# Whole-row masks beside the weights, raw weight matrices by batch, and a first group done plainly with a quarter of it between two units

**Profiler page.** The page is one execution under the profiler, slowest core; times in us unless marked ns, Lnnn a source line. Parts: engine busy times, 40 slices in busy tenths (PEclk is TensorE's granted clock), DMA queues, the critical chain, the costliest instruction groups (busy, mean ns, idle before and its releaser), DMA issues.

```text
span 70.1 us, 1552 instructions
## 1 busy us (share of the span) xinstructions
PE 62.1 (89%) x670; PEld 57.2 (82%) x670; DVE 48.5 (69%) x34; ACT 50.9 (73%) x42; POOL 10.4 (15%) x18
## 2 busy tenths in 40 slices
PE   3939999966898999999999997799999999999920
PEld 1135989756677999999999996799999999999910
DVE  2207089964966999993994999999999995070110
ACT  0703568753789999999999999999979995003720
POOL 5400595099421000000000000000000000000000
PEclk9999999999999999999999999999999999999999
DMA  0799999999900004979999979999959428837293
GB/s 0 183 354 425 418 439 425 421 407 421 397 37 0 0 0 89 383 292 393 306 376 400 271 290 390 358 325 325 386 215 411 187 86 362 341 124 294 96 377 134
DMA packets 5046, 19.52 MB, mean 278 GB/s; under 512 B 560, under 2 KB 1200, under 8 KB 4016
## 3 DMA queue, kind: packets, MB, share of 16 engines
q1 hardware_dynamic: 4464, 19.01, 71.2%
q10 hardware_dynamic: 576, 0.43, 2.1%
HBM read 11.04 MB, written 8.39 MB: 277 GB/s over the span
## 4 chain that ended last, share of the span: by engine, by line
PE 81%; DMA 5%; issue 4%; ACT 2%; DVE 2%; POOL 1%; POOLq 1%
PE slots L354 21%; PE slots L355 20%; PE slots L356 20%; PE slots L306 11%; DMA few_masks<-in_few 5%; PE slots L300 3%; PE slots L418 3%; PE slots L398 2%; DVE w_raw L558 2%; ACT w_raw L473 1%; PE slots L403 1%; ACT weights L502 1%; POOL weights L271 1%; POOLq L57 0%; POOLq L269 0%
## 5 line engine op out<-in xcount | busy, mean ns | idle before, releaser
L354 PE MATMUL slots<-x_hi,w_hi 128*128 128x256 f32 x120 | 34.2, 285 | 0.9 <-issue 0.9
L355 PE MATMUL slots<-x_lo,w_hi 128*128 128x256 f32 x120 | 33.6, 280 | 0.0
L356 PE MATMUL slots<-x_hi,w_lo 128*128 128x256 f32 x120 | 33.4, 278 | 0.0
L354 PEld LDWEIGHTS slots<-x_hi,w_hi 128*128 128x128 f32 x120 | 22.5, 188 | 1.2 <-issue 1.1
L355 PEld LDWEIGHTS slots<-x_lo,w_hi 128*128 128x128 f32 x120 | 22.6, 188 | 0.0
L356 PEld LDWEIGHTS slots<-x_hi,w_lo 128*128 128x128 f32 x120 | 22.6, 188 | 0.0
L540 DVE TENSOR_TENSOR w_lo<-w_raw,w_hi 128x2048 fp32r<-128x2048 f32 (+1 forms) x9 | 17.3, 1928 | 1.2 <-ACT w_hi L452 1.2
L531 DVE TENSOR_TENSOR x_lo<-x_ring,x_hi 128x2048 fp32r<-128x2048 f32 (+1 forms) x8 | 16.2, 2020 | 2.3 <-ACT x_hi L446 2.2
L461 ACT ACTIVATE weights<-slots,smalls 128x1024 f32<-128x1024 f32 x12 | 13.0, 1120 | 5.5 <-PE slots L356 5.5
L452 ACT CAST w_hi<-w_raw 128x2048 fp32r<-128x2048 f32 (+1 forms) x9 | 14.5, 1623 | 0.2 <-DVE w_raw L558 0.2
L446 ACT CAST x_hi<-x_ring 128x2048 fp32r<-128x2048 f32 (+1 forms) x8 | 13.6, 1696 | 0.5 <-DMA x_ring<-in_x 0.5
(11 more groups left out here) (26 smaller groups left out, 18.2 us busy)
## 6 DMA issues: line engine op xcount, KB each, us to landing
x_ring<-in_x SPq DMA_DIRECT2D x8, 1024.0 KB, 9.3
out<-weights SPq DMA_DIRECT2D x15, 512.0 KB, 3.8
weights<-in_weight SPq DMA_DIRECT2D x3, 512.0 KB, 6.4
weights<-in_weight SPq DMA_DIRECT2D x2, 256.0 KB, 4.2
x_ring<-in_mask SPq DMA_DIRECT2D x1, 256.0 KB, 4.1
out<-weights SPq DMA_DIRECT2D x1, 256.0 KB, 2.4
masks_off<-in_mask_off ACTq DMA_DIRECT2D x1, 128.0 KB, 4.9
out<-weights SPq DMA_DIRECT2D x1, 128.0 KB, 2.4
```

The source lines that it names most:

```text
L354: nc.tensor.matmul(dst, wh, xh, start=(k == 0), stop=False)
L355: nc.tensor.matmul(dst, wh, xl, start=False, stop=False)
L356: last = nc.tensor.matmul(dst, wl, xh, start=False, stop=(k == KC - 1))
```

**Starting point.**

| what | before |
|---|---|
| time, median of 3 runs | 71.5 us (71.32 to 71.78) |
| profiled execution: its own time, and its span | 71.93 us, 70.1 us |
| TensorE, VectorE, ScalarE, GpSimd busy | 89%, 69%, 73%, 15% |
| TensorE in the chain of waits | 81% |
| wait for the few masks, until | 4.72 us |
| spreading matmuls on TensorE (L398) | 4.72 to 6.38 us |
| first instruction of unit 0 on TensorE (L300) | 6.85 us |
| last matmul of the chain ends | 67.1 us |
| bytes moved, mean rate | 19.52 MB, 278 GB/s |

**Task.**

```python
# x (32, 256, 256), cond (32, 8), weight (8, 256, 256), mask (256, 256), bias (256,)
masked_w = weight * mask[None, :, :]
w_bot = jnp.einsum('bg,got->bot', cond, masked_w)
out = x + (jnp.einsum('bnt,bot->bno', x, w_bot) + bias)
```

**Patch.** Each pair of units gets its weights and its masks of the diagonal side in one transfer of whole rows (`masked`, 512 KB) into the last two buffers of the x ring, and the other side's weights in one of 256 KB. The spreading by TensorE and ScalarE is gone; VectorE (pair 0) and GpSimd (pairs 1 to 3) multiply in two halves each. `w_raw` is laid out by batch, so that plain matmuls read it in place and GpSimd gathers nothing. All of group 0 is plain; a quarter of it (two batches, the first half of the output channels) runs between units 5 and 6, where ScalarE and VectorE also split the first pieces of group 1's matrices. Group 0 of x is loaded in two halves, PSUM slots are renumbered, and nine warming matmuls replace five and a filler. (Empty lines are left out of the diff, and "..." marks what else is.)

```diff
-WARM = 5
-FILL = 1
-PLAIN = 2
-PARTS = 2
+EARLY = 6
+WARM = 9
 AT_BIAS = B * RT
-SMALL = AT_BIAS + HO
-def conditional_residual(nc, x, small, weight, few, mask, mask_off, out):
+AT_MASKS = AT_BIAS + HO
+SMALL = AT_MASKS + SIDES * SPAN
...
-        w_raw = sb("w_raw", [P, RUNS, B, RT])
+        w_raw = sb("w_raw", [P, B, KC * O])
...
+        def staged(j):
+            return x_ring[:, XS - 2 + j // 2, (j % 2) * SLOT:(j % 2 + 1) * SLOT]
...
+        pieces = ((0, NB // 2, 0), (NB // 2, NB, 0), (0, NB, 1))
+        def raw_part(g, lo=0, hi=NB, h=None):
+            v = w_raw[:, NB * g + lo:NB * g + hi, :]
+            return v if h is None else v.rearrange("p b (k o) -> p b k o", k=KC)[:, :, :, h * P:(h + 1) * P]
...
-            return slots[:, (2 * g + h) % SLOTS, :]
+            return slots[:, (2, 0, 3, 1)[(2 * g + h) % SLOTS], :]
+        def unit_slot(u, side):
+            if u < EARLY:
+                return slots[:, 2 * (u % 2) + side, :]
+            return slots[:, ((0, 2), (3, 1))[u % 2][side], :]
+        early = slots[:, 1, 0:BANK]
...
-            sp.dma_start(blocks[:, 0, :], weight[0, :, 0:BANK]).then_inc(first_loaded[0], 16)
-            sp.dma_start(masks[:, 0, :], mask).then_inc(first_mask_loaded, 16)
-            sp.dma_start(blocks[:, 1, :], weight[0, :, BANK:SLOT]).then_inc(first_loaded[1], 16)
-            for j in range(1, PAIRS):
-                sp.dma_start(weights[:, j, :], weight[j]).then_inc(pair_loaded[j - 1], 16)
-            for g in range(XS - 1):
-                load_group(g)
+            def load_pair(j):
+                sp.dma_start(staged(j), masked[j]).then_inc(masked_loaded[j], 16)
+                sp.dma_start(blocks[:, 2 * j + 1, :], weight[j]).then_inc(others_loaded[j], 16)
+            def load_half(lo, hi):
+                return sp.dma_start(part_x(x_ring[:, 0], lo, hi), part_x(x[0], lo, hi))
+            load_pair(0)
+            load_pair(1)
+            sp.dma_start(masks_off[:].rearrange("p u m r -> p (u m r)"), mask_off).then_inc(masks_off_loaded, 16)
+            load_pair(2)
+            load_half(0, NB // 2).then_inc(half_x_loaded, 16)
+            load_pair(3)
+            load_half(NB // 2, NB).then_inc(x_loaded[0], 16)
+            load_group(1)
             sp.wait_ge(masked_by_dve, 2)
-            sp.wait_ge(masked_by_pool, PAIRS - 1)
+            sp.wait_ge(masked_by_pool, 2)
+            load_group(XS - 2)
...
-                pool.wait_ge(pair_loaded[j - 1], 16)
-                pool.wait_ge(masks_ready, 1 if j == 1 else 2)
-                nc.gpsimd.tensor_tensor(blocks[:, 2 * j, :], blocks[:, 2 * j, :], masks[:, j, :],
-                                        ALU.mult).then_inc(masked_by_pool, 1)
-            def gather(h, k):
-                if k == h:
-                    pool.wait_ge(raw_by_act, (h + 1) * UNITS // HO)
-                else:
-                    pool.wait_ge(raw_by_dve, (h + 1) * UNITS // HO)
-                at = k * RUNS // 2 + h * RUNS // 4
-                nc.gpsimd.tensor_copy(w_first(h, k).rearrange("p b (m r) -> p m b r", r=RT),
-                                      w_raw[:, at:at + RUNS // 4, 0:PLAIN, :]).then_inc(w_first_ready, 1)
-            pool.wait_ge(raw_by_act, UNITS // HO)
-            pool.wait_ge(raw_by_dve, UNITS // HO)
-            gather(0, 1)
-            gather(0, 0)
-            pool.wait_ge(x_loaded[0], 16)
-            nc.gpsimd.tensor_copy(part_x(x_hi[:, 0], PLAIN, NB), part_x(x_ring[:, 0], PLAIN, NB)).then_inc(first_x_hi, 1)
-            pool.wait_ge(first_x_hi, 1)
-            nc.gpsimd.tensor_tensor(part_x(x_lo[:, 0], PLAIN, NB), part_x(x_ring[:, 0], PLAIN, NB),
-                                    part_x(x_hi[:, 0], PLAIN, NB).bitcast(F32), ALU.subtract).then_inc(first_x_lo, 1)
-            pool.wait_ge(others_ready, UNITS)
-            pool.wait_ge(diagonal_ready, UNITS)
-            gather(1, 0)
-            gather(1, 1)
+                pool.wait_ge(masked_loaded[j], 16)
+                for i in range(2):
+                    nc.gpsimd.tensor_tensor(blocks[:, 2 * j, half_of(i)], staged(j)[:, 0:BANK][:, half_of(i)],
+                                            staged(j)[:, BANK:SLOT][:, half_of(i)], ALU.mult).then_inc(masked_by_pool, 1)
...
-                if u == 1:
-                    pe.wait_ge(masks_ready, 2)
-                if u >= 2:
+                if 2 <= u < EARLY:
                     pe.wait_ge(raw_by_act, u - 1)
+                elif u == EARLY:
+                    pe.wait_ge(raw_by_act, u)
+                elif u > EARLY:
+                    pe.wait_ge(raw_by_dve, u - 1)
                 identity(on)
                 identity(on + 1)
                 if u == 0:
                     pe.wait_ge(smalls_loaded, 16)
-                if u < 2:
-                    pe.wait_ge(first_loaded[u], 16)
-                if u >= 2:
+                if 2 <= u <= EARLY:
                     pe.wait_ge(raw_by_dve, u - 1)
-                if u >= 2 and u % 2 == 0:
-                    pe.wait_ge(pair_loaded[u // 2 - 1], 16)
+                elif u > EARLY:
+                    pe.wait_ge(early_by_act, 1)
+                if u % 2 == 0:
+                    pe.wait_ge(others_loaded[u // 2], 16)
                 weigh(off, 0, False)
                 weigh(off + 1, 0, False)
-                if u < 2:
-                    pe.wait_ge(masked_by_dve, u + 1)
-                if u >= 2 and u % 2 == 0:
-                    pe.wait_ge(masked_by_pool, u // 2)
                 for q in range(QU):
+                    if u == 0 and q % 2 == 0:
+                        pe.wait_ge(masked_by_dve, q // 2 + 1)
+                    elif u % 2 == 0 and q % 2 == 0:
+                        pe.wait_ge(masked_by_pool, u - 1 + q // 2)
                     weigh(on, q, True)
...
-            pe.wait_ge(spread_ready, 1)
-            pe.wait_ge(few_loaded, 16)
-            for n in range(PARTS):
-                for i in range(QU):
-                    rows = slice(i * ROWS, (i + 1) * ROWS)
-                    last = nc.tensor.matmul(few_wide[:, i, :].rearrange("p (j n t) -> p n j t", j=PAIRS - 1, n=PARTS)[:, n],
-                                            spread[rows, n * QU * RT:(n + 1) * QU * RT, :].rearrange("p f g -> p (f g)"),
-                                            few_masks[rows, :].rearrange("p (j t) -> p j t", j=PAIRS - 1), start=True, stop=True)
-            last.then_inc(mask_spread, 1)
-            for _ in range(FILL):
-                nc.tensor.matmul(slots[:, 0, 0:BANK], zeros[:, 0:P], zeros[:], start=True, stop=True)
-            for u in range(UNITS):
+            def multiply_first(dst, h, lo, hi):
+                for b in range(lo, hi):
+                    for k in range(KC):
+                        last = nc.tensor.matmul(dst[:, (b - lo) * N:(b - lo + 1) * N],
+                                                w_raw[:, b, k * O + h * P:k * O + (h + 1) * P],
+                                                x_ring[:, 0, (k * NB + b) * N:(k * NB + b + 1) * N],
+                                                start=(k == 0), stop=(k == KC - 1))
+                return last
+            for u in range(EARLY):
                 weigh_unit(u)
+            pe.wait_ge(raw_by_act, EARLY - 1)
+            pe.wait_ge(raw_by_dve, UNITS // HO)
+            pe.wait_ge(half_x_loaded, 16)
+            multiply_first(early, 0, 0, NB // 2).then_inc(early_ready, 1)
+            for u in range(EARLY, UNITS):
+                weigh_unit(u)
             pe.wait_ge(raw_by_act, UNITS - 1)
-            pe.wait_ge(raw_by_dve, UNITS - 1)
             pe.wait_ge(x_loaded[0], 16)
-            for h in range(HO):
-                pe.wait_ge(w_first_ready, KC * (h + 1))
-                for b in range(PLAIN):
-                    for k in range(KC):
-                        nc.tensor.matmul(product(0, h)[:, b * N:(b + 1) * N], w_first(h, k)[:, b, :],
-                                         x_ring[:, 0, (k * NB + b) * N:(k * NB + b + 1) * N],
-                                         start=(k == 0), stop=(k == KC - 1))
-            pe.wait_ge(first_x_lo, 1)
-            pe.wait_ge(w_lo_ready, 1)
-            for h in range(HO):
-                for b in range(PLAIN, NB):
-                    last = multiply(0, h, b, product(0, h)[:, b * N:(b + 1) * N])
-                last.then_inc(products_ready, 1)
+            multiply_first(product(0, 0)[:, BANK:SLOT], 0, NB // 2, NB).then_inc(products_ready, 1)
             pe.wait_ge(raw_by_act, UNITS)
             pe.wait_ge(raw_by_dve, UNITS)
+            multiply_first(product(0, 1), 1, 0, NB).then_inc(products_ready, 1)
             for g in range(1, GROUPS):
                 multiply_group(g)
...
-            act.wait_ge(mask_spread, 1)
-            for lo, hi in ((1, 2), (2, PAIRS)):
-                nc.scalar.copy(masks[:, lo:hi, :].rearrange("p j (q t) -> p q j t", q=QU),
-                               few_wide[:, :, (lo - 1) * P:(hi - 1) * P].rearrange("p q (j t) -> p q j t", t=P)
```

(140 more changed lines are left out.)

30 lines of the change are left out of this document (14 added, 16 removed).

**Effect.** The kernel now needs 5.4% less time.

The changed kernel took 67.44 us (median of 4 runs, 67.36 to 67.82) against 71.41 us for the kernel before beside it (4 runs, 70.97 to 71.78): a ratio of 0.9455, 95% interval 0.940 to 0.951. It is 4.0 us faster; 0.7 us were forecast. The profiled spans differ by as much: 70.1 us before, 66.0 us after.

A forecast was written before the change was run, and what follows sets the result against it. TensorE was taken to bound the kernel from the first unit of mask-and-weigh work on. The start -2.0, first group +1.6 and halt -0.3 summed to -0.7 us: 70.8 us from 71.5, range 69.9 to 71.8.

The forecast's parts named there:

- 2.0 us won at the start: First unit: first weighing matmul at 6.0 instead of 7.43 (1.4 us), plus 0.6 us from nearly the later pace.
- 1.6 paid in the first group: Group 0: all plain 1.2 us more, 0.6 lost waiting for VectorE's last mask, removed gathers' waits about 0.2 back.
- 0.3 won at a halt: Unit 5: TensorE's halt of 1.26 us expected to stay, perhaps partly behind the new waits, 0.3 us.
- the first weighing at 6.0: First unit: with 768 KB in front of it, its first weighing matmul comes at 6.0 instead of 7.43.
- 0.6 us for nine warming matmuls instead of five: First unit: warming reaches to about 5.3, so the unit should run at nearly the later pace, 0.6 us gained.
- 0.6 us of waiting: After unit 5: VectorE's last mask comes 7.0 us later, when TensorE has done 6.4 us of work; 0.6 lost.
- the plain matmuls: Group 0: all plain takes 8.0 us against 6.8 for half plain, half split; 1.2 us more.
- The removed gathers: First group: their waits fall away, about 0.2 us, counted against its cost.
- the groups behind group 1 as fixed: Seven split groups, a matmul every 0.12 us, stay as before; only the stretch up to group 1 matters.

**Why the prediction was wrong.**

**The outcome.** The forecast had 2.0 us won at the start, 1.6 paid in the first group and 0.3 won at a halt, 0.7 us in all; the second and the third of these steps failed, and a fourth, 0.9 us at group 4, was missing. The time fell from 71.41 to 67.44 us because TensorE comes to the units 1.7 us earlier and two halts, of 1.3 and 0.9 us, are gone, one of them covered by a quarter of the first group that used to stand elsewhere; it has hardly less to do (62.1 us busy before, 61.5 after). By the two traces:

| piece | before | after | won |
|---|---|---|---|
| first weighing matmul | 7.43 | 5.75 | 1.7 |
| from there to the end of unit 5, without the halt | 8.20 | 7.77 | 0.4 |
| halt of TensorE in unit 5 | 1.26 | none | 1.3 |
| from the end of unit 5 (16.89, 13.52) to group 1, the detour's quarter included after | 9.14 | 9.45 | -0.3 |
| wait at the first matmul of group 4 | 0.89 | none | 0.9 |

Their sum is 4.0 us. The 0.4 belongs to the halt: behind it the last five weighing matmuls of unit 5 took 0.49 us (16.40 to 16.89), where the 27 ahead of it took 0.91, so with the slow restart the halt cost about 1.6 us (an estimate from these figures). The main thing that the forecast had wrong is the quarter of group 0 between units 5 and 6, whose surroundings were entered as a loss: put behind unit 7 again, with the splits, the kernel took 69.87 us (ratio 0.9735 to the kernel before, against 0.9455), 2.0 us more. It fills two idle stretches at once, the halt (0.84 us when it came back) and the wait for the last copies out of PSUM (1.11 us).

**The start: right on the loads, 0.4 us too large.** The prediction put the first weighing at 6.0 from when the bytes ahead of it would land, and it came at 5.75 (the last of them landed at 5.32). It also counted 0.6 us for nine warming matmuls instead of five, as if the first unit would then run at the later pace. In the profiled execution it did not: the first unit took 1.59 us in the chain after, 1.52 before, and only from the second on does the pace hold. The trace's clock record shows why: its first row, at the full level, starts at 6.86, when most of the first unit (5.45 to 7.28 in the timeline) is over; in the kernel before it starts at 9.26, at that unit's end. Ahead of the first row nothing is recorded, and a stretch there reads 1.00 all the same, so the 1.0 read from 4.6 us on does not show the full clock up to 9.26. Still, the warming is needed: with five, the changed kernel took 68.88 us, 1.1 us more, and the first three units ran slowly. The start thus gave 1.6 us, not 2.0. By itself it was no sure gain: the new start with the old gathers took 69.51 us in its one run at full clock and 71.4 to 72.6 in the others, against 71.63 for the kernel before, as GpSimd, waiting for x that now lands at 15.5, held TensorE up for 2.0 us.

**The first group: forecast to cost 1.6 us, it cost 0.3.** Two sizes were wrong. First, the casts and subtractions between the units were priced by rows of 1024 elements per partition (1.04 and 1.22 us each); a piece is two batches of one half of the output channels, 512 elements, and two casts took 1.14 us together, two subtractions 1.29. So VectorE's last mask ended 5.5 us after unit 5 (19.04 against 13.52), not 7.0, and TensorE never waited for it: units 6 and 7 took 2.3 us in both kernels (16.89 to 19.22 before, 15.54 to 17.87 after), where 0.6 us of waiting had been forecast. Second, the plain matmuls took 1.99 + 5.10 = 7.1 us up to the start of group 1, not 8.0, against 6.8 for the half-split group: the row of 1.99 for 8 instructions runs to the end of its last matmul, and in a longer run the next one starts before that (24 took 5.45 us, not 6.0). The removed gathers, forecast to give 0.2, had held TensorE for 0.18, and that wait lies inside the 6.8.

**The halt in unit 5: forecast to stay but for 0.3 us, it vanished whole, 1.3 us, 1.6 with its slow restart.** The prediction gave no cause for it; the runs show where it comes from. It is no property of unit 5. Counting TensorE's traced instructions (weight loads, matmuls, waits), it stands behind the 449th in every kernel that has it: with 22 matmuls ahead of the units that is in unit 5, with 9 it is in unit 6. It ends 1.3 to 1.5 us after a 16 KB packet of the instruction queue has landed. Times in us, from the trace's packets and TensorE's records:

| kernel | packet | TensorE at the 449th | packet's end to resuming |
|---|---|---|---|
| before | 13.93 to 15.03 | stopped 15.14, went on 16.40 | 1.37 |
| before, a second trace | 13.76 to 14.86 | 15.26, 16.35 | 1.49 |
| before, VectorE finishing half of group 0 | 14.05 to 15.14 | 15.11, 16.45 | 1.31 |
| before with the new start alone | 11.97 to 13.05 | 13.90, 14.49 | 1.44 |
| after, all of group 0 behind unit 7 | 12.68 to 13.64 | 14.20, 15.03 | 1.39 |
| after, 36 small warming matmuls | 10.35 to 11.28 | 12.51, 12.73 | 1.45 |
| before, x held back | 11.03 to 12.42 | no halt, reached at 14.65 | |
| after, five warming matmuls | 12.92 to 13.92 | no halt, reached at 17.04 | |
| after | 12.97 to 13.96 | no halt seen: the quarter runs from 13.55 to 15.54 | |

In the changed kernel the packet plus 1.4 us is 15.4, and TensorE has work in hand until 15.54; its 450th instruction, a weight load, starts at 15.47, 1.5 us behind the packet as elsewhere. Its eight plain instructions take 2 us where eight of a unit take some 0.2 (32 in 0.93), so the same stretch of the stream lasts just long enough. That the place is one of the stream was tried directly: 27 more small matmuls ahead of the units brought a halt back, of 0.22 us, in the middle of unit 5. That the packet is late because of the data was tried too: with the x loads held back and the DMA engines 0.06 to 0.11 busy it started 1.1 us after TensorE's 193rd instruction, not 3.5, and the kernel before had no halt in its units. The Trainium skill, "Runtime: NRT & Kernel Launch" (Instruction fetch mechanics), says that instructions are refilled in blocks of 16 KiB and that crossing a block is "mostly hidden". The size agrees with the packets here, 16,384 bytes each. The second held for the later packets and not for the first under a full DMA, where the crossing cost 0.22 to 1.34 us in six of the nine traces.

**The wait at group 4: not in the prediction at all, 0.9 us.** The chain of waits of before showed it as "issue" at 43.34, and the prediction took the groups behind group 1 as fixed. It is a wait for VectorE: TensorE stopped at the first matmul of group 4 and went on at 44.22, when VectorE's low part of group 4's matrices had ended (44.12). No instruction packet fits it: one starts at 44.32, behind the wait. VectorE was late since it had idled 2.2 us in two waits for ScalarE's casts of x, the first of them behind two evictions of group 0 of 2.1 us. These are the rows of the kernel before, the evictions, the wait and the late low part:

```profile
28.90 2.10 ACT L461 ACTIVATE weights<-slots,smalls 128x1024 f32<-128x1024 f32 x2
...
32.90 2.29 DVE L531 TENSOR_TENSOR x_lo<-x_ring,x_hi 128x2048 fp32r<-128x2048 f32 x1 [1.11 <-ACT x_hi L446]
...
41.84 2.28 DVE L540 TENSOR_TENSOR w_lo<-w_raw,w_hi 128x2048 fp32r<-128x2048 f32 x1
```

The change gives one of those evictions to VectorE, which has the idle time for it, and does half of the other in the detour. Giving the one eviction to VectorE in the kernel before, and nothing else, took the wait away: 70.66 us, ratio 0.9847 (0.977 to 0.992), 1.1 us less.

**What to carry to other kernels.**

An "issue" gap on the bounding engine is a term of the sum. Compare the start of the instruction behind it with the ends of its producers: if one ends just there (44.12 and 44.22 here), it is a dependency, and moving work between the producers removes it; if none does, look at the instruction packets and at which instruction of the stream it stands. Where many short matmuls run into such a place while the data queues are full, a few long ones put there, with data that is ready, can cover it, as they did here. And price a new instruction by the size that the code gives it, not by that of its nearest relative.

**What was not expected of the hardware.**

- TensorE halts for instructions. It stopped 0.22 to 1.34 us at one place of its stream, up to 1.5 us after the packet had landed. What fills those last 1.4 us stays open. The later packets bring no halt because they land long before their place: in the kernel after they land at 19.86 and 28.35, and 256 and 512 instructions behind the 449th TensorE is at 26.93 and 41.89, since from group 1 on it starts a matmul only every 0.12 us.
- Nine warming matmuls, 4.0 us of work right ahead of the units, do not fix when TensorE gets fast. In the kernel after the two identity matmuls of unit 0 took 0.61 us at 5.14 and 0.39 at 7.09; with the same nine and the old gathers they took 0.39 already at 4.66, and that unit's weighing 1.17 us instead of 1.82. With five, 0.65 us was still seen at 11.13. The sums by stretch read 1.00 throughout, but the clock record itself starts late, and in all nine traces its first row falls where the pace changes: at 4.11, 5.39, 6.80 and 6.86 us with nine warming matmuls or their columns, 11.65 with five, and 9.26 to 9.82 in the four traces with five, the spreading and a filler. Two identity matmuls took 0.61 to 0.66 us ahead of it and 0.38 to 0.41 behind it (0.49 where it fell among them, 0.46 right behind a halt). No row gives the level ahead of it, but the pace points to the lower one. The Trainium skill, "TensorE: Matmul & The Clock Gate" (Wait — 56ns, not 53.3ns?), states that back-to-back matmuls of 512 columns start 426.7 ns apart at 1.2 GHz; the weight loads of the warming matmuls in the kernel after start 0.43 us apart (3.30, 3.72, 4.15), which agrees with that level.
- After an idle stretch of 2.0 us the mean granted clock of the next 3.8 us was 0.55 (the new start with the old gathers), nearly all of it at the lower level of 1.2 GHz. In the kernel after, whose TensorE never idles for more than 0.12 us once it has begun the units, it stays at 1.00 from 6.86 until its matmuls are done.
